# Routing and the shared expert moved, in four groups of four batches, from behind the batch loop into its last iterations

### Which function is being tuned?

```python
x = x + _L0_xattn_ref(_layernorm(x), ctx_768, ...)
x = x + _L0_ffn_ref(_layernorm(x), ...)
x = x + _L1_xattn_ref(_layernorm(x), ctx_768, ...)
x = x + _L1_ffn_ref(_layernorm(x), ...)

def _L1_ffn_ref(x, Wg_s, Wu_s, Wd_s, Wg, Wu, Wd, Wr, rb):
    B, S, H, I, E_ROUTED, TOP_K = (8, 512, 256, 512, 8, 2)
    def _expert(x, Wg, Wu, Wd):
        return silu(x @ Wg.T) * (x @ Wu.T) @ Wd.T
    shared = _expert(x, Wg_s, Wu_s, Wd_s)
    logits = einsum('bsh,eh->bse', x, Wr) + rb
    probs = sigmoid(logits)
    scores, idx = top_k(probs, TOP_K)
    cw = (one_hot(idx, E_ROUTED) * scores[..., None]).sum(-2)
    out = shared
    for e in range(E_ROUTED):
        out = out + cw[..., e:e + 1] * _expert(x, Wg[e], Wu[e], Wd[e])
    return out
```

### What does the change do?

The arena is laid out anew so that eight slots for routed expert weights lie over buffers of the loop, while the shared expert, a ring of six staging buffers and the routing tiles lie over the attention buffers. The weights load from the end of the last batch's attention on, one part at a time, as soon as its slot is free (`slot_free`). For 12 of the 27 parts the low half is computed by GpSimd instead of VectorE, with one more copy on ScalarE. Norm, routing and shared expert of a group are cut into small functions; those of groups 0 and 1 are placed between the stages of iteration 19 (the norm's first steps and scatters of GpSimd at the end of iteration 18), those of group 2 in iteration 20 with the rest of group 1, and group 3 follows the loop. Gate and up products rotate through three PSUM banks per group in place of four. The routed blocks and the gather stay as they were.

```diff
+POOL_PARTS = frozenset((3, 5, 7, 9, 11, 13, 15, 17, 19, 21, 23, 25))
 CHB = 4
 CH = CHB * T
 NCH = NB // CHB
+SIZES = (4, 4, 4, 4)
+NG = len(SIZES)
+STARTS = [sum(SIZES[:g]) for g in range(NG + 1)]
+NPART = 3 * NEXP
+RINGS = 6
...
+        slots = top[0]
         w1q = carve(128, (2, HID), BF16)
         w2q = carve(128, (8, D), BF16)
         uq = pair(128, (2, 128))
         uk = pair(128, (2, 128))
         uv = pair(128, (2, D))
-        film = top[0]
+        assert top[0] == slots + 2 * WE
+        b1row = carve(T, (HID,), F32)
+        g2row = carve(T, (HID,), F32)
+        h2row = carve(T, (HID,), F32)
+        assert top[0] == slots + 4 * WE
...
+        def attention_done(eng):
+
+            eng.wait_ge(a_x, NB)
+            eng.wait_ge(d_k, NB)
+            eng.wait_ge(d_v, 2 * NB)
+
...
+        def expert_at(n):
+
+            e, k = n // 3, n % 3
+            x = 2048 * k + (WE * (e - 1) if e else 0)
+            w = W if e else W0
+            return w[:, x:x + 1024], w[:, x + 1024:x + 2048]
+
+        def slot_free(eng, e):
+
+            for semaphore, count in {1: ((d_q, NB),), 2: ((b_t2k, NB),), 3: ((c_s, H1 * NB), (b_x, NB), (d_vm, NB)),
+                                     4: ((c_mi, NB), (c_mo, NB)), 5: ((c_mi, NB), (c_mo, NB), (b_x, NB))}.get(e, ((c_xo, NB),)):
+                eng.wait_ge(semaphore, count)
+
...
+        BK_P = [(4, 5, 6)] * (NG - 1) + [(0, 1, 2)]
+        BK_R = 7
+        RANK_AT, COUNT_AT = 128, 256
...
-            sp.wait_ge(c_xo, NB)
+            attention_done(sp)
             sp.dma_start(aux, t["ident"][:, 128:AUX]).then_inc(s_aux, 16)
-            for e in range(NEXP):
-                if e >= 2:
-                    sp.wait_ge(x_wl, x_wl_0 + 3 * (e - 1))
-                for k, (name, a) in enumerate((("e_gate", 2), ("e_up", 2), ("e_down", 4))):
-                    sp.dma_start(estage[:, e % 2, k, :].rearrange("p (k n) -> p k n", k=a),
-                                 t[name][e].rearrange("(k p) n -> p k n", p=128)).then_inc(x_wd[e % 2][k], 16)
+            for n in range(NPART):
+                e, k = n // 3, n % 3
+                if n >= RINGS:
+                    part_done(sp, n - RINGS)
+                name, a = (("e_gate", 2), ("e_up", 2), ("e_down", 4))[k]
+                sp.dma_start(estage[:, n % RINGS, :].rearrange("p (k n) -> p k n", k=a),
+                             t[name][e].rearrange("(k p) n -> p k n", p=128)).then_inc(x_wd[n % RINGS], 16)
...
+            def x_turn(g):
+                if g == 0:
+                    attention_done(pe)
+                    pe.wait_ge(a_e, H0 * NB)
+                    pe.wait_ge(a_pt, H0 * NB)
+                    pe.wait_ge(a_On, 2 * NB)
+                elif g < NG - 1:
+                    pe.wait_ge(x_oa, x_oa_0 + STARTS[g])
+                for q in range(SIZES[g]):
+                    pe.wait_ge(x_z, x_z_0 + STARTS[g] + q + 1)
+                    for k in range(2):
+                        i = nc.tensor.transpose(bank(BK_P[g][k], 128, T, q * T), ze[:, q, k * 128:(k + 1) * 128],
+                                                identf[0:T, 0:T])
+                i.then_inc(x_tr, 1)
+
+            def x_logits(g):
...
+            def x_gate(g, i4):
+                n, cols_ = g * 4 + i4, SIZES[g] * T
+                if i4 == 0:
+                    pe.wait_ge(x_zl, x_zl_0 + g * 2 + 2)
+                    part_done(pe, 0)
+                elif i4 >= 2:
+                    pe.wait_ge(x_h, x_h_0 + n - 1)
+                for k in range(2):
+                    i = mm3(bank(gate_bank(g, i4), 128, cols_), wslice(W0, 0, 0, k, EI, i4 * 128, 128),
+                            part(ZT[g % 2], A, k, slice(0, cols_)), k == 0, k == 1)
+                i.then_inc(x_gu, 1)
+
+            def x_up(g, i4):
+                n, cols_ = g * 4 + i4, SIZES[g] * T
+                if i4:
+                    pe.wait_ge(x_si, x_si_0 + n)
+                else:
+                    part_done(pe, 1)
+                for k in range(2):
+                    i = mm3(bank(up_bank(g, i4), 128, cols_), wslice(W0, 0, 1, k, EI, i4 * 128, 128),
+                            part(ZT[g % 2], A, k, slice(0, cols_)), k == 0, k == 1)
+                i.then_inc(x_gu, 1)
+
...
                 probs_turned(i - 3, 12)
+                if i == 19:
+                    x_turn(0)
                 d_turned(i - 4)
                 scores(i - 3, 7)
+                if i == 20:
+                    x_down(1, 3)
                 c_spectrum(i - 5)
                 if i == 4:
                     s4d(1, 7)
+                if i == 19:
+                    x_logits(0)
+                    x_gate(0, 0)
+                    x_up(0, 0)
+                    x_gate(0, 1)
+                    x_up(0, 1)
+                    x_gate(0, 2)
+                    x_ranks(0)
+                    x_up(0, 2)
+                    x_gate(0, 3)
+                    x_up(0, 3)
                 d_queries(i - 4)
                 keys(i - 2, 0)
...
+                if i == 20:
+                    x_turn(2)
+                    x_logits(2)
+                    x_gate(2, 0)
...
-            turn_tokens(0)
-            logits(0)
-            for g in range(1, NCH):
-                turn_tokens(g)
-                ranks(g - 1)
-                logits(g)
-            ranks(NCH - 1)
-            for n in range(NB):
-                i = mm(bank(2, 128, NR, 64), onesb, mall[:, n, :], start=n == 0, stop=n == NB - 1)
...
-            gate_up(0)
-            for c in range(1, NCH):
-                gate_up(c)
-                down(c - 1)
-            down(NCH - 1)
+            x_turn(3)
+            x_logits(3)
+            x_gate(3, 0)
+            x_up(3, 0)
+            x_gate(3, 1)
+            x_ranks(3)
+            x_up(3, 1)
+            x_gate(3, 2)
+            x_count()
+            x_up(3, 2)
+            x_gate(3, 3)
+            x_up(3, 3)
+            x_down(3, 0)
+            x_down(3, 1)
+            x_down(3, 2)
+            x_down(3, 3)
 
...
+            def x_weight(n):
+                if n % 3 == 0:
+                    slot_free(act, n // 3) if n else attention_done(act)
+                act.wait_ge(x_wd[n % RINGS], x_wd_0[n % RINGS] + (n // RINGS + 1) * 16)
+                copy(expert_at(n)[0], estage[:, n % RINGS, :], WS).then_inc(x_wh, 1)
+                if n in POOL_PARTS:
+                    act.wait_ge(x_wh, x_wh_0 + n + 1 + sum(k in POOL_PARTS for k in range(n)))
+                    copy(estage[:, n % RINGS, :], estage[:, n % RINGS, :], WS).then_inc(x_wh, 1)
...
+            x_weight(18)
+            x_weight(19)
+            x_weight(20)
+            x_rows(3)
+            x_weight(21)
+            x_high(3, 0)
+            x_weight(22)
+            x_high(3, 1)
+            x_weight(23)
+            x_weight(24)
+            x_sigmoid(3)
+            x_silu(3, 0)
+            x_weight(25)
...
+            x_rsqrt(3)
+            x_weight(19)
+            x_rows_low(3)
+            x_weight(21)
+            x_weight(23)
+            x_weight(25)
+            x_scatter(3)
...
+                if i == 19:
+                    x_low(0, 1)
+                    x_weight(0)
+                    x_scale(1)
+                    x_weight(1)
+                    x_bias(0)
+                    x_weight(2)
+                    x_stats(2)
+                    x_times(0, 0)
+                    x_choose(0)
+                    x_times(0, 1)
+                    x_hidden_low(0, 0)
+                    x_place(0)
+                    x_times(0, 2)
+                    x_hidden_low(0, 1)
+                if i == 20:
+                    x_combine(1, 3)
                 f_shifted(i - 6)
                 d_low(i - 4)
...
+            x_stats(3)
+            x_weight(18)
+            x_scale(3)
+            x_weight(20)
+            x_low(3, 0)
+            x_weight(22)
+            x_low(3, 1)
+            x_bias(3)
+            x_weight(24)
+            x_choose(3)
+            x_times(3, 0)
+            x_place(3)
+            x_times(3, 1)
+            x_hidden_low(3, 0)
             x_table()
+            x_times(3, 2)
+            x_hidden_low(3, 1)
+            x_weight(26)
+            x_times(3, 3)
+            x_hidden_low(3, 2)
+            x_hidden_low(3, 3)
+            x_combine(3, 0)
+            x_combine(3, 1)
+            x_combine(3, 2)
+            x_combine(3, 3)
```

More of the change, by code:

```diff
@@ L119, in build @@
         uv = pair(128, (2, D))
-        film = top[0]
+        assert top[0] == slots + 2 * WE
[3 more added lines that the diff above has]
+        assert top[0] == slots + 4 * WE
+        work = top[0]
+        zb = carve(T, (D,), F32)
+        q1 = carve(T, (D,), BF16)
+        hq1 = carve(128, (2, T), BF16)
+        ub = carve(T, (HID,), F32)
+        q2 = carve(T, (HID,), BF16)
+        hq2 = carve(128, (8, T), BF16)
+        q1T = carve(128, (T,), F32)
+        k1T = carve(128, (G,), F32)
+        vm8 = carve(128, (2, G), U8)
```

(269 more changed lines are left out.)

740 lines of the change are left out of this document (345 added, 395 removed).

### What did one profiled run look like?

The page is one execution under the profiler, slowest core; times in us unless marked ns, Lnnn a source line. Parts: engine busy times, 40 slices in busy tenths (PEclk is TensorE's granted clock), DMA queues, the critical chain, the costliest instruction groups (busy, mean ns, idle before and its releaser), DMA issues.

```text
span 1573.7 us, 29776 instructions
## 1 busy us (share of the span) xinstructions
PE 1344.0 (85%) x10342; PEld 990.0 (63%) x10342; DVE 1117.5 (71%) x2865; ACT 791.9 (50%) x1800; POOL 533.3 (34%) x711
## 2 busy tenths in 40 slices
PE   2798989999999999999999999997553378899960
PEld 1576757777777777777777777775343336555530
DVE  6635497888898988988989889887744676233323
ACT  3545464765666756757667567563123144333320
POOL 2727022333343333323323333233331550111125
PEclk9889789999999999999999999996665589999985
DMA  8500030101101011011010110000003252111114
GB/s 200 166 12 3 4 95 23 46 1 46 36 11 46 1 46 46 1 46 39 9 45 17 30 46 1 2 1 1 1 1 124 81 173 91 47 48 55 54 44 121
DMA packets 80768, 73.18 MB, mean 47 GB/s; under 512 B 15552, under 2 KB 70496, under 8 KB 80624
## 3 DMA queue, kind: packets, MB, share of 16 engines
q1 hardware_dynamic: 75360, 59.23, 13.1%
q0 software_dynamic: 4752, 11.93, 2.6%
q10 hardware_dynamic: 512, 0.11, 0.0%
HBM read 45.33 MB, written 25.94 MB: 45 GB/s over the span
## 4 chain that ended last, share of the span: by engine, by line
PE 75%; DVE 10%; issue 5%; POOL 4%; ACT 3%; DMA 2%; SPq 1%; DVEq 0%; POOLq 0%; ACTq 0%
PE psum L728 10%; PE psum L830 10%; PE psum L729 8%; PE psum L730 8%; PE psum L748 8%; PE psum L807 7%; DVE arena L1960 3%; PE psum L739 3%; PE psum L740 3%; ACT arena L1310 3%; PE psum L923 2%; PE psum L1262 2%; PE psum L1264 2%; PE psum L1263 2%; POOL arena L1944 2%
## 5 line engine op out<-in xcount | busy, mean ns | idle before, releaser
L1310 ACT ACTIVATE arena<-psum 125x336 f32<-125x336 f32 (+13 forms) x852 | 392.6, 493 | 469.9 <-PE psum L748 199.2
L1697 POOL TENSOR_TENSOR arena<-arena 112x256 f32<-112x256 f32 (+8 forms) x512 | 385.5, 763 | 714.1 <-DVE arena L1954 488.6
L728 PE MATMUL psum<-arena 128*128 128x112 f16 (+8 forms) x1452 | 379.7, 282 | 56.3 <-DVE arena L1957 22.1
L729 PE MATMUL psum<-arena 128*128 128x112 f16 (+8 forms) x1452 | 375.5, 278 | 0.0
L730 PE MATMUL psum<-arena 128*128 128x112 f16 (+8 forms) x1452 | 374.0, 278 | 0.0
L1960 DVE SCALAR_TENSOR_TENSOR arena<-arena 112x256 f32<-112x256 f32 (+8 forms) x315 | 231.9, 749 | 67.0 <-DMA arena<-routed_outputs,arena 34.0
L728 PEld LDWEIGHTS psum<-arena 128*128 128x128 f16 (+2 forms) x1452 | 171.6, 118 | 137.0 <-issue 76.0
L1957 DVE TENSOR_TENSOR arena<-psum,arena 112x512 f32<-112x512 f32 (+7 forms) x255 | 141.6, 557 | 150.9 <-ACT arena L1310 121.3
L748 PE MATMUL psum<-arena 112*125 112x112 f32 (+2 forms) x1136 | 191.7, 285 | 50.2 <-DVE arena L1957 16.1
L830 PEld LDWEIGHTS psum<-arena 125*112 125x112 f32 x1536 | 180.6, 183 | 41.3 <-issue 28.0
L748 PEld LDWEIGHTS psum<-arena 112*125 112x125 f32 (+2 forms) x1136 | 157.0, 182 | 76.1 <-DVE arena L1957 18.9
(11 more groups left out here) (115 smaller groups left out, 1627.2 us busy)
## 6 DMA issues: line engine op xcount, KB each, us to landing
routed_rows<-arena SPq DMA_DIRECT2D x12, 1280.0 KB, 6.4
arena<-in_e_gate_dram SPq DMA_DIRECT2D x9, 512.0 KB, 3.8
arena<-in_e_up_dram SPq DMA_DIRECT2D x9, 512.0 KB, 5.0
arena<-in_e_down_dram SPq DMA_DIRECT2D x9, 512.0 KB, 6.1
arena<-in_ctx_dram SPq DMA_DIRECT2D x16, 281.2 KB
routed_outputs<-arena SPq DMA_DIRECT2D x35, 128.0 KB, 1.7
arena<-in_L_ffn_w_dram SPq DMA_DIRECT2D x4, 512.0 KB, 5.7
arena<-in_L_xattn_W_dram SPq DMA_DIRECT2D x4, 512.0 KB, 3.7
```

Source lines behind the costliest of these rows:

```text
L728: mm(o, lh[0], rh[0], start=first, stop=False)
L729: mm(o, lh[0], rh[1], start=False, stop=False)
L1310: return nc.scalar.activation(o, i, ACT.Copy, scale=scale)
L1697: return nc.gpsimd.tensor_tensor(o, a, b, op)
```

### How long did it take before?

| | |
|---|---|
| time, median of 3 runs | 1572.22 us (1562.91 to 1573.58) |
| profiled execution, time | 1575.54 us |
| profiled execution, span | 1573.7 us |
| TensorE (PE) matmul busy | 1344.0 us, 85% |
| VectorE (DVE) busy | 1117.5 us, 71% |
| ScalarE (ACT) busy | 791.9 us, 50% |
| GpSimd (POOL) busy | 533.3 us, 34% |

### What did the forecast say?

No engine was taken as the limit: drain and routing were chains of waits between engines. From 1572 us, the tail loses 85 and the drain gains 40, giving 1527 us, between 1495 and 1558.

### Did it help?

New time over old: 0.9702, so faster.

| | before | after |
|---|---|---|
| time, median | 1572.9 us (1562.91 to 1578.09) | 1524.49 us (1523.49 to 1527.18) |
| profiled execution, span | 1573.7 us | 1525.3 us |
| last exponent of batch 15's first attention, at | 1068.5 us | 1061.2 us |
| from there to the last output of the loop (drain) | 128.4 us | 183.3 us |
| from there to the first block's rows being turned (tail) | 140.8 us | 44.8 us |

The ratio of the times is 0.9702, 95% interval 0.9652 to 0.9752: 48.4 us or 3.0% faster. The three marks are found in the trace by the start of the attention's last exponent sum on ScalarE, by the end of the last addition into `x` on GpSimd, and by the first transposition of a block's rows on TensorE.

The account below looks back on a forecast made before the run.

Parts of the forecast that it names:

- The tail falls from 133 to 48 us.: Behind the loop: routing and shared expert's 133.2 us give way to 48 us before the first block; the tail loses 85 us.
- A third to a half of the moved work is hidden, so the drain grows by 40 us.: In the drain: half to two thirds of three groups' moved work is not hidden, adding 40 us.
- GpSimd's scatters and round trips ahead of batch 15's steps hold it up.: In the drain: queues run in order, so waiting groups delay batch 15; GpSimd gets 50 us, 26 of it scatters.
- Nine of the 27 weight parts still come after the last output and fit there.: After the last output: nine parts remain, ScalarE needing 9 x 1.04 us, within 48 us to the first block.
- Tail and drain make up the whole sum.: Whole kernel: only tail and drain change, 1572 - 85 + 40 = 1527 us.
- The way to the slower side: Drain and tail: nothing overlaps, 100 us drain plus 55 us tail, 1594 us; slower by over 1% 0.07.

### Why was the prediction right, and where its terms were off?

The main cause of the gain is the overlap of routing and shared expert of twelve batches with the last batch's own chain of waits. With these three groups put back behind the loop, and the weights still loading early, the kernel took 1566.0 us against 1524.5 us: 41.5 of the 48.4 us gone.

Two stretches of the traces show where. The drain runs from the last exponent of batch 15's first attention to the last output of the loop, the tail from there to the first block of routed rows:

| | drain | tail | both |
|---|---|---|---|
| kernel before | 128.4 us | 140.8 us | 269.2 us |
| weights early, groups behind the loop | 137.8 us | 128.5 us | 266.3 us |
| kernel after | 183.3 us | 44.8 us | 228.1 us |

The three groups cost 83.7 us where they stand by themselves behind the loop, and 45.5 us where they run beside batch 15. The difference, 38.2 us, is the overlap; early weights and the rest of the change bring 2.9 us in the two stretches, and 7.3 us lie ahead of them.

The prediction was 1527 us, from a tail 85 us shorter and a drain 40 us longer. The measured time was 1524.5 us. Step by step:

- *The tail falls from 133 to 48 us.* Right in kind and size. Between the same two marks it fell from 140.8 to 44.8 us, by 96.0 us, 11 more than forecast. The prediction's 133 us ended at the shared expert's last step, while its 48 us ran to the first block; by one mark for both, the forecast of what is left was 3 us too high, and the stretch of before 8 us too short.
- *A third to a half of the moved work is hidden, so the drain grows by 40 us.* Right that a part is hidden, mis-sized in the drain: it grew by 54.9 us, from 128.4 to 183.3. The moved work itself was sized well (57, 55 and 50 us forecast for TensorE, VectorE and GpSimd, 53, 63 and 55 measured). The 40 us did not follow from the stated share: half to two thirds of 50 to 57 us is 25 to 38 us. Nor did the work simply fill the drain's idle time, against which the prediction set it: TensorE was idle for 51 us of the drain before and 53 us after, VectorE for 50 and 42, GpSimd for 85 and 84. What went is idle time behind the loop. There the three groups took 83.7 us, with TensorE busy for 64 of them, VectorE for 45 and GpSimd for 32, and now these waits run beside those of batch 15.
- *GpSimd's scatters and round trips ahead of batch 15's steps hold it up.* The moved work does hold batch 15 up, but no single part of it is the cause. Left out for these groups, each edit in one trace, the scatters shortened the drain by 10.0 us, the shared expert by 4.4, both together by 19.6, the whole routing with its scatters by 22.3. With the splits of fifteen weight parts moved behind the loop it was 13.1 us shorter. Of the 45.5 us that the groups cost in the drain, routing and shared expert, each left out alone, account for 26.7; how the rest divides among norm, transposes, splits and parts that cover for each other stays open.
- *Nine of the 27 weight parts still come after the last output and fit there.* Right: the tail with nine parts is 44.8 us. With 24 parts there it was 64.9 us, and the kernel took 1534.9 us, 10.4 us more than with the change.
- *Tail and drain make up the whole sum.* Not quite: the last attention exponent came 7.3 us earlier. About half of this has nothing to do with where the groups stand: in the middle of the loop, where both kernels run the same steps, an exponent starts at 568.95 us in the kernel after and at 572.41 us in the kernel before, 3.5 us later. At this exponent all seven kernels with the new layout were 3.0 to 6.4 us ahead of the one trace of the kernel before. The profiled executions do not explain it, as both were 2.6 to 2.7 us over their medians. The cause was not tried.

So two terms of the sum were off, by 11 us and 15 us in opposite directions, and a third of 7 us was missed; they cancelled to 3 us. The direction and the mechanism were foreseen; that the number came this close is luck. The way to the slower side, no overlap at all with a time of 1594 us, did not come: its closest relative, all groups behind the loop with the weights early, took 1566.0 us.

The chain of waits also misled. By its lines the scatters stood for 13.3% of the 183.3 us from the attention's end to the last output, 24 us, yet without them the stretch fell by 10.0 us. The chain then ran through other work: TensorE's f16 products held 30% of it, in place of 17%. So what a part holds on the chain is the most that its removal can be expected to give, not what it gives where other queues are nearly as late.

### What carries over to other kernels?

Work that waits behind a loop for its last result, but needs only earlier batches, is worth moving into the loop's drain even when the drain has little idle time that can be filled: price what it adds to the drain against the whole chain that disappears behind the loop (here 45.5 against 83.7 us for the three groups). In this case the moved work of the busiest engine was an upper estimate of what it added: TensorE's 54 us for the groups, which added 45.5, and ScalarE's 27 us for the early weights, which added 9.4. Whether that holds elsewhere was not tried. Do not expect one part to be the cost of such a move: here leaving out any one kind of the moved work gave 4 to 22 us of 55. Use one pair of marks for both kernels when a stretch is sized.

### What did the runs show of the hardware that was not expected?

VectorE and GpSimd held each other up where their large elementwise steps met. In the kernel with 24 weight parts behind the loop, the timeline shows (start, us, what, shape; a line with x4 is a run of four instructions under the shape of the first, and three of the four in both GpSimd runs are low halves of 128x1024):

```profile
1235.39 1.22 DVE L2228 SCALAR_TENSOR_TENSOR arena<-arena 128x1024 f16<-128x1024 f32 x1
...
1235.57 8.18 POOL L1937 TENSOR_TENSOR arena<-arena 112x4 f32<-112x4 f32 x4 [2.21 <-DVE arena L2222]
1237.54 7.33 DVE L2222 TENSOR_SCALAR arena<-arena 112x256 f32<-112x256 f32 x4 [0.92 <-POOL arena L1937]
...
1247.29 10.19 POOL L1937 TENSOR_TENSOR arena<-arena 112x1024 f16<-112x1024 f32 x4 [3.55 <-ACT arena L1453]
...
1254.32 4.25 DVE L2228 SCALAR_TENSOR_TENSOR arena<-arena 128x1024 f16<-128x1024 f32 x1 [0.90 <-ACT arena L1453]
```

The same low half of a weight part took VectorE 1.22 us early in that stretch, and 4.25 us when it came into a run of GpSimd's own subtractions; it ended 1.1 us after that run (1258.57 against 1257.48 us). The four scalings of a group took 7.33 us, 6.36 us of it the first one, which stood until GpSimd's run was over. In the kernel after, where one low half of GpSimd stands beside them in place of three, the chain has them at 3.18 us:

```profile
1248.69 3.18 DVE arena L2227 x4
```

The Trainium skill's page "SBUF — State Buffer", section "SBUF: two separate sides", states that VectorE and GpSimd share one pair of ports, and that a GpSimd instruction and a VectorE instruction of certain kinds (with two SBUF inputs, for one) exclude each other from it for a whole instruction, so that the one that starts second waits. The trace agrees: a low half, which has two inputs, took 4.25 us against 1.22 us beside a GpSimd that is busy from 1247.29 us for 10.19 us, and ended right behind it. GpSimd pays too: its twelve low halves in that tail took 2.22 us in the mean, its eight in the drain of the kernel after 2.12 us. So a low half given to GpSimd is not free for VectorE; what this cost the kernel as a whole was not measured.

The granted clock of TensorE followed the moved work: 0.65 in the drain before, 0.80 after, and 0.62 when the shared expert of the three groups was left out. That kernel gave TensorE 38 us less to do in the drain and shortened it by only 4.4 us; that the lower clock ate part of the difference is argued, not shown. Over drain and tail together, nearly the same matmuls (993, 991 and 990 instructions) kept TensorE busy for 160.5 us before, 165.7 us with the groups behind the loop and 155.5 us after; how much of the overlap's gain is this faster clock stays open.
